# The weighted sum of an attention turned round: exponentials stationary, eight value columns streamed

### What is the reference?

```python
q, k, v = qkv(...)                              # [b, 8 heads, 1024, 8]
attn = jnp.einsum('bhnd,bhmd->bhnm', qn, kn) * scale + bias
attn = jax.nn.softmax(attn, axis=-1)
out = jnp.einsum('bhnm,bhmd->bhnd', attn, v).transpose(0, 2, 1, 3).reshape(b, N, c)
o0, o1 = (out[..., :c // 2], out[..., c // 2:])
out = jnp.concatenate([_lin(o0, proj1_w, proj1_b), _lin(o1, proj2_w, proj2_b)], axis=-1)
```

### What does the change do?

Before, a weighing matmul held 32 padded columns of the values (8 of them in use) stationary and streamed 128 columns of turned exponentials; the result lay channel by query, with its heads 32 rows apart, in two groups of four heads. After, the turned exponentials (128 x 128) are stationary and the 8 value columns are streamed; the result lies query by channel and takes one bank instead of two. The bank that this frees takes the second half of each unit's transposes. The division by the row sums is one VectorE operation for all heads, and the projection is done once, from 64 rows, at the end of the second group; the slot that ended the first group is empty.

```diff
@@ -991,12 +989,12 @@
 
         w_qkv = k.sbuf(ctx, "attn_w_qkv", [C, 3 * C])
         b_qkv = k.sbuf(ctx, "attn_b_qkv", [1, 3 * C])
-        w_proj = k.sbuf(ctx, "attn_w_proj", [P, 2, C])
+        w_proj = k.sbuf(ctx, "attn_w_proj", [C, C])
         b_proj = k.sbuf(ctx, "attn_b_proj", [1, C])
         scales = k.sbuf(ctx, "attn_scales", [P, 1, HEADS])
         ident16 = k.sbuf(ctx, "attn_ident16", [P, P], BF16)
         bias = k.sbuf(ctx, "attn_bias", [P, BIAS_ROWS, W])
-        value = k.sbuf(ctx, "attn_value", [P, TILES, HEADS, LANE])
+        value = k.sbuf(ctx, "attn_value", [P, TILES, HEADS, DIM])
         turned = k.sbuf(ctx, "attn_turned", [P, 2, PAIRS, N], BF16)
         norms = k.sbuf(ctx, "attn_norms", [P, TILES, 2 * HEADS])
         low = k.sbuf(ctx, "attn_low", [P, UNITS])
@@ -1019,8 +1017,8 @@
 
         qk, squares = (logits[:, i, :].rearrange("p (t h d) -> p t h d", t=TILES, d=DIM) for i in range(2))
         ln_squares = logits[:, 1, 0:TILES * C].rearrange("p (t c) -> p t c", c=C)
-        inverse = logits[:, 0, :]
-        spread = logits[:, 1, :].rearrange("p (t h s) -> p t h s", t=TILES, s=LANE)
+        attended = logits[:, 1, 0:TILES * C].rearrange("p (t h d) -> p t h d", t=TILES, d=DIM)
+        attended_tokens = logits[:, 1, 0:TILES * C].rearrange("p (t c) -> p t c", c=C)
         by_expert = logits[0:EXPERTS, 0, :]
         mixed = logits[:, 1, 0:HALF]
         probs, probs_t, act_out = work[:, 0], work[:, 1], work
@@ -1034,6 +1032,8 @@
         front = flat_ps[:, 0:N]
         middle = flat_ps[:, N:N + HALF]
         back = flat_ps[:, N + HALF:2 * N + HALF]
+        values_ps = back[:, 0:HALF]
+        turned_ps = (middle, back[:, HALF:N])
         strip_ps = front.bitcast(BF16).rearrange("p (a n) -> p a n", a=2)
         router_ps = front[:, 0:TILES * EXPERTS].rearrange("p (t e) -> p t e", e=EXPERTS)
         proj_ps = middle.rearrange("p (t c) -> p t c", c=C)
@@ -1354,7 +1354,7 @@
             def score(i, m):
                 h, t = divmod(i, TILES)
                 rows = slice(h % 2 * STRIP, h % 2 * STRIP + STRIP)
-                if i % GROUP:
+                if i:
                     pe.wait_ge(*biased.now(m, i))
                 for half in range(2):
                     last = nc.tensor.matmul(front[:, halves[half]], turned[rows, 0, h // 2, t * P:t * P + P],
@@ -1364,24 +1364,21 @@
             def turn(i, half, m):
                 if half == 0:
                     pe.wait_ge(*probs_ready.now(m, i + 1))
-                    if i % GROUP:
-                        pe.wait_ge(*taken.now(m, 2 * i))
-                else:
-                    pe.wait_ge(*taken.now(m, 2 * i + 1))
+                if i:
+                    pe.wait_ge(*taken.now(m, 2 * i - 1 + half))
                 for j in range(TILES // 2):
                     at = half * TILES // 2 + j
-                    last = nc.tensor.transpose(middle[:, j * P:j * P + P], probs[:, i % 2, at * P:at * P + P],
+                    last = nc.tensor.transpose(turned_ps[half][:, j * P:j * P + P], probs[:, i % 2, at * P:at * P + P],
                                                c["ident"][:])
                 last.then_inc(probs_turned.sem, 1)
 
             def weigh(i, half, m):
                 h, t = divmod(i, TILES)
                 pe.wait_ge(*taken.now(m, 2 * i + half + 1))
-                lane = h % (HEADS // 2) * LANE
                 for n in range(TILES // 2):
                     at = half * TILES // 2 + n
-                    last = nc.tensor.matmul(back[lane:lane + LANE, t * P:t * P + P], value[:, at, h, :],
-                                            probs_t[:, i % 2, at * P:at * P + P],
+                    last = nc.tensor.matmul(values_ps[:, t * C + h * DIM:t * C + h * DIM + DIM],
+                                            probs_t[:, i % 2, at * P:at * P + P], value[:, at, h, :],
                                             start=(at == 0), stop=(at == TILES - 1))
                 last.then_inc(values_ready.sem, 1)
 
@@ -1447,33 +1444,28 @@
                     pe.wait_ge(*turned_ready.now(m))
                     score(0, m)
                 elif unit is not None:
-                    if unit % GROUP < GROUP - 1:
+                    if unit < UNITS - 1:
                         score(unit + 1, m)
                     turn(unit, 0, m)
-                    if unit % GROUP:
+                    if unit:
                         weigh(unit - 1, 1, m)
                     turn(unit, 1, m)
                     weigh(unit, 0, m)
-                elif group is not None:
-                    pe.wait_ge(*spread_made.now(m, group + 1))
+                elif group == 1:
+                    weigh(UNITS - 1, 1, m)
+                    pe.wait_ge(*divided.now(m))
                     k.settle(pe)
                     for j in range(TILES):
-                        last = nc.tensor.transpose(front[:, j * P:j * P + P],
-                                                   spread[:, j].rearrange("p h s -> p (h s)"), c["ident"][:])
-                    last.then_inc(inverse_turned.sem, 1)
-                    weigh((group + 1) * GROUP - 1, 1, m)
-                    pe.wait_ge(*out_taken.now(m, group + 1))
+                        last = nc.tensor.transpose(front[0:C, j * P:j * P + P], attended_tokens[:, j, :], c["ident"][:])
+                    last.then_inc(out_turned.sem, 1)
+                    pe.wait_ge(*out_taken.now(m))
                     for j in range(TILES):
-                        last = nc.tensor.matmul(proj_ps[:, j, :], channels[:, j * P:j * P + P], w_proj[:, group, :],
-                                                start=True, stop=(group == 1))
-                        if group == 0:
-                            last = nc.tensor.matmul(proj_ps[:, j, :], c["ones"][0:1, :], b_proj[:],
-                                                    start=False, stop=True)
+                        nc.tensor.matmul(proj_ps[:, j, :], channels[0:C, j * P:j * P + P], w_proj[:],
+                                         start=True, stop=False)
+                        last = nc.tensor.matmul(proj_ps[:, j, :], c["ones"][0:1, :], b_proj[:], start=False, stop=True)
                     last.then_inc(projected.sem, 1)
-                    if group == 0:
-                        score(GROUP, m)
-
-                        pe.wait_ge(*joined.now(m, 1))
+                elif group == 0:
+                    pass
                 elif q == TOKENS_SLOT:
                     pe.wait_ge(*renormed.now(m))
                     k.settle(pe)
@@ -1654,11 +1646,13 @@
                         act.wait_ge(*probs_turned.now(m, 2 * unit + half + 1))
                         if unit >= 2:
                             act.wait_ge(*values_ready.now(m, 2 * (unit - 2) + half + 1))
-                        nc.scalar.activation(probs_t[:, unit % 2, halves[half]], middle,
+                        nc.scalar.activation(probs_t[:, unit % 2, halves[half]], turned_ps[half],
                                              ACT.Copy).then_inc(taken.sem, 1)
-                elif group is not None:
-                    act.wait_ge(*inverse_turned.now(m, group + 1))
-                    nc.scalar.activation(inverse, front, ACT.Copy).then_inc(inverse_ready.sem, 1)
+                elif group == 1:
+                    act.wait_ge(*out_turned.now(m))
+                    nc.scalar.activation(channels[0:C, :], front[0:C, :], ACT.Copy).then_inc(out_taken.sem, 1)
+                elif group == 0:
+                    pass
                 elif q == TOKENS_SLOT:
                     square(1, stage[:, :, 0, :], m)
                     square(2, stage[:, :, 1, :], m)
@@ -1849,16 +1843,16 @@
                     window = bias[:, first:first + H, :].rearrange("p u j -> p (u j)")
                     v_.tensor_tensor_reduce(logits[:, unit % 2, :], front, window, -1.0, HUGE,
                                             ALU.add, ALU.min, low[:, unit:unit + 1]).then_inc(biased.sem, 1)
-                elif group is not None:
-                    heads = slice(group * HEADS // 2, (group + 1) * HEADS // 2)
-                    dve.wait_ge(*probs_ready.now(m, (group + 1) * GROUP))
-                    step.then(v_.reciprocal(row_inv[:, :, heads], row_sum[:, :, heads]))
-                    v_.tensor_copy(spread, over(row_inv[:, :, heads], LANE)).then_inc(spread_made.sem, 1)
-                    dve.wait_ge(*inverse_ready.now(m, group + 1))
-                    dve.wait_ge(*values_ready.now(m, 2 * (group + 1) * GROUP))
-                    v_.tensor_tensor(channels[:], back, inverse, ALU.mult).then_inc(out_taken.sem, 1)
-                    dve.wait_ge(*projected.now(m, group + 1))
+                elif group == 1:
+                    dve.wait_ge(*probs_ready.now(m))
+                    step.then(v_.reciprocal(row_inv[:], row_sum[:]))
+                    dve.wait_ge(*values_ready.now(m))
```

(27 more changed lines are left out.)

### What does the profiler show before the change?

One profiled execution on the slowest core, in us unless ns is written; L12 is line 12 of the kernel. 1 busy time (PEld: TensorE's weight loads), 2 busy tenths in 40 slices (PEclk: granted clock), 3 DMA queues, 4 the chain that ended last, 5 costly groups with the idle time before them and its releaser, 6 DMA issues. The chain is left out here.

```text
span 17484.4 us, 164357 instructions
## 1 busy us (share of the span) xinstructions
PE 12451.9 (71%) x49944; PEld 6648.9 (38%) x49944; DVE 11835.1 (68%) x14835; ACT 4789.1 (27%) x7486; POOL 10401.8 (59%) x10841
## 2 busy tenths in 40 slices
PE   7777776766666676666666666676666665899987
PEld 4334343333334333433343334333433342455542
DVE  2356775677567656765776577657765777899975
ACT  3223332222222222222222222222222223222235
POOL 0356676777777777777777777777777774000012
PEclk9777877876777677777777777777777777999988
DMA  1122332233223222322232233223322331000000
GB/s 44 34 66 61 82 87 56 73 96 81 60 77 91 76 62 77 96 71 64 78 96 68 66 82 96 63 66 84 96 63 66 87 93 42 5 1 1 1 6 17
DMA packets 792047, 1106.71 MB, mean 63 GB/s; under 512 B 479968, under 2 KB 587713, under 8 KB 790285
## 3 DMA queue, kind: packets, MB, share of 16 engines
q0 software_dynamic: 440320, 864.71, 18.7%
q1 hardware_dynamic: 350824, 231.19, 5.8%
HBM read 1048.17 MB, written 49.00 MB: 63 GB/s over the span
## 5 line engine op out<-in xcount | busy, mean ns | idle before, releaser
L1943 DVE TENSOR_TENSOR def_patches<-def_patches,def_sums_ps 128x1344 f32<-128x1344 f32 (+3 forms) x1408 | 1974.7, 1402 | 2605.8 <-DMA def_patches<-def1b_table,def_index 738.1
L1201 POOL DMA_INDIRECT def_patches<-def2a_table,def_index x3136 | 3000.9, 957 | 1200.3 <-issue 938.0
L1201 POOL DMA_INDIRECT def_patches<-def2b_table,def_index x3136 | 2978.7, 950 | 1022.8 <-issue 934.0
L1383 PE MATMUL pre_ps<-pre_work,attn_value 128*32 128x128 f32 x18432 | 3186.7, 330 | 0.0
L1945 DVE TENSOR_REDUCE def_sums_ps<-def_patches 128x336 f32<-128x1344 f32 (+3 forms) x1408 | 3093.7, 2197 | 48.5
L1383 PEld LDWEIGHTS pre_ps<-pre_work,attn_value 128*32 128x32 f32 x18432 | 2232.7, 132 | 743.8 <-issue 548.4
L1360 PE MATMUL pre_ps<-attn_turned 64*128 64x512 bf16 x2304 | 842.5, 452 | 2286.1 <-DVE attn_low L1850 2093.3
L1373 PE MATMUL pre_ps<-ident,pre_work 128*128 128x128 f32 x9216 | 1985.0, 353 | 644.5 <-ACT pre_work L1650 606.9
L1650 ACT ACTIVATE pre_work<-pre_logits,attn_low 128x1024 f32<-128x1024 f32 x1152 | 1320.1, 1146 | 3672.8 <-DVE attn_low L1850 3672.3
L1657 ACT ACTIVATE pre_work<-pre_ps 128x512 f32<-128x512 f32 x2304 | 1375.9, 597 | 3287.6 <-PE pre_ps L1373 3278.6
L1850 DVE CUSTOM_DVE_ANT_0 pre_logits<-pre_ps,attn_bias 128x1024 f32<-128x1024 f32 x1152 | 1410.5, 1224 | 875.3 <-PE pre_ps L1360 372.8
(11 more groups left out here) (339 smaller groups left out, 13542.4 us busy)
## 6 DMA issues: line engine op xcount, KB each, us to landing
attn_bias<-bias_windows SPq DMA_DIRECT2D x576, 240.0 KB
def_patches<-def2a_table,def_index POOLq DMA_INDIRECT x3136
def_patches<-def2b_table,def_index POOLq DMA_INDIRECT x3136
def_patches<-def1a_table,def_index POOLq DMA_INDIRECT x1600
def_patches<-def1b_table,def_index POOLq DMA_INDIRECT x1600
def_patches<-def0a_table,def_index POOLq DMA_INDIRECT x576
def_patches<-def0b_table,def_index POOLq DMA_INDIRECT x576
def_stage<-mid_normed SPq DMA_DIRECT2D x34, 256.0 KB
```

The source lines that it names most:

```text
L1201: nc.gpsimd.indirect_dma_start(patches[:, n % BUFFERS, (t - first) * s.patch:(t - first + 1) * s.patch], None, v.table[:], bass.IndirectOf ...
L1383: last = nc.tensor.matmul(back[lane:lane + LANE, t * P:t * P + P], value[:, at, h, :], probs_t[:, i % 2, at * P:at * P + P], start=(at == ...
L1943: step.then(v_.tensor_tensor(corners, corners, over(shares, one), ALU.mult))
```

### How long did it take before?

| what | value |
|---|---|
| time, median of 3 runs | 17466.56 us (17454.75 to 17469.5) |
| profiled execution, its own time | 17486.21 us |
| span of the profile | 17484.4 us |
| PE busy | 12451.9 us (71%) |
| DVE busy | 11835.1 us (68%) |
| POOL busy | 10401.8 us (59%) |
| ACT busy | 4789.1 us (27%) |
| mean granted clock of TensorE | 0.788 |
| weighing matmuls (L1383) | 18432 instructions, 3186.7 us busy, mean 330 ns |
| turns of the exponentials (L1373) | 9216 instructions, 1985.0 us busy, mean 353 ns |
| gathers of POOL (L1201), wait put down to issue | 3222.0 us over 10455 times |
| the same, waits on VectorE's combining (L1949) | 248.3 + 178.9 us |

### What was expected?

GpSimd's gathers were taken to bound about 2000 to 14000 us, TensorE the first image; losses of 130, 40 and 50 less 45 given back made +175 us, so 17640 us, range 17435 to 17840 (slower 0.62).

### Faster or slower?

The edit cost 0.98% of the run time.

The changed kernel takes 17633.7 us (median of 4 runs, 17624.5 to 17644.11) against 17463.44 us beside it: a ratio of 1.0098, with a 95% interval of 1.0081 to 1.0116. It is about 170 us slower, and its profile has a span of 17642.2 us, 157.8 more than before.

A forecast was written before the change was run, and what follows sets the result against it.

The forecast's parts named there:

- The clock, predicted from one stretch: First image: 64-column matmuls behind 128-column loads ran at clock 0.50, and eight columns stream less still, so the clock may be lost.
- nothing is won at the same clock: Weighing: eight instructions took about 1.0 us at full clock, and 128-column loads need about as much.
- The unit's time: First image: 2 x 2.1 + 2 x 1.05 + 0.85 makes 7.15 us per unit, 3.1 more than before.
- The 2.1: Estimated us for eight new weighing instructions at clock 0.50, from a short matmuls' pair of 0.61 us.
- The warm stretches: First image: allowed for when 198 us over 64 units, less 30 of hidden bias waits, was set at 130.
- the predicted 130 less some 15: First image: 130 us lost to longer units; about 15 us saved there by removing one of two group ends.
- The end of a group: One of two group ends removed: about 15 us in the first image, later mostly hidden.
- Where the rest was lost: Beyond the first image: about 40 us in the second image, 50 in the steady stage with colder TensorE.
- the gathers set the pace: About 2000 to 14000 us: GpSimd's gathers with issue fill about 97%; tenths of a us per unit move nothing.
- later group ends and smoother gathers: Part of the 45 us that group ends and smoother gathers were to give back.
- the wait for one bank: In each attention unit, a wait counted among what the change removes; no separate size given.

### Why was the prediction right, and which of its steps were not?

**The main cause** is TensorE's granted clock in the opening of the program. Eight-column streams behind 128-column weight loads leave it at 0.50 where it had been 0.91, so that an attention unit (one head, 128 queries) in the first image takes 5.97 us instead of 4.05, although at equal clock the new form is no longer (0.96 against 1.06 us for half a unit's weighing at full clock, 1.72 against 1.92 at 0.50). The opening is the part of the program (up to 2784 us in the new kernel) in which the first four images pass, before the steady stage, where GpSimd's gathers set the pace; the first image lost 75 us, the second 23, the third and fourth 58. Two runs show the clock's part from both sides. With the old weighing left as it was and only its streams cut to 8 columns in seven of eight key tiles, the first image's clock fell from 0.91 to 0.51 and a kernel with less work took 17519.38 us against 17465.47 before. With eight instructions of 512 streamed columns added to each unit of the new form, their result thrown away, the clock in the first image rose to 1.00, and the unit's own work took 3.8 us of a unit instead of 5.97.

**The clock, predicted from one stretch, was right.** The prediction read off a stretch of 64-column matmuls, busy 4.00 of 4.00 us at a clock of 0.50, that still shorter streams would leave the clock low. They did: 200.00 of 200.00 us busy at 0.50 in the first image. The Trainium skill (TensorE: Matmul & The Clock Gate, "What's actually happening") says that the gate follows how busy the engine has been. Busy in the sense of a profile's busy column it was not here: the engine was busy throughout and had the lower clock.

**That nothing is won at the same clock was right of the pace and wrong of the whole.** The prediction took 128-column loads to cost as much as the old streams of 128 columns. They do: within a half's weighing the instructions start 213 ns apart in both kernels at a clock of 0.50, and 110 ns before and 112 ns after at full clock, so the loads by themselves are not the loss. But half a unit's weighing is 0.10 us shorter at full clock and 0.20 us at 0.50, and the next turn starts 0.21 us behind the last weighing instruction's start where it had been 0.35 (both at 0.50). TensorE's work of a whole new unit takes 3.20 us at full clock, where the old unit's took 3.76 of its 4.05; what the opening would have gained at that clock was not measured.

**The unit's time was too long.** The prediction summed 7.15 us from twice a half's weighing of 2.1, twice four turns of 1.05 and scores of 0.85. Measured was 5.97. In the new kernel the weighing takes 1.56 us to the next turn's start (371.05 to 372.61) and four turns 0.92 to the next weighing's (370.13 to 371.05). The 2.1 was the term most mis-sized: it was estimated from a pair of short matmuls of another shape (0.61 us), although the step above, that the loads cost what the old streams had, would have given the old 1.84 us at most. By 1.92 us more per unit, 64 units would lose 123 us; from the first bias pass to the last the image grew by 66 (from 312.08 to 378.35), as most pauses for a new window of the bias stayed near 7.9 us in both kernels and one group end was gone. The warm stretches that the prediction allowed for did not come: none of the weighing halves that the trace holds whole up to 600 us ran at the upper level. So the first image cost 75 us and not the predicted 130 less some 15.

**The end of a group was sized well.** The slot that ended the first group of four heads, now empty, went from 21.4 us between two bias passes (250.22 to 271.61) to 7.8 (286.80 to 294.61) in the first image: 13.6 us won, against 15 predicted.

**Where the rest was lost was wrong.** The prediction had 40 us in the second image and 50 in the steady stage. Measured were 23 and 0.3, and 58 in the third and fourth image, which the prediction had left out. These two are laid into the last 128 slots of the opening, more than one of their 88 steps to a slot, and TensorE holds them up more: its clock there fell from 0.80 to 0.59, it was busy 1143.92 of 1397.80 us after and 956.47 of 1339.90 before, and VectorE's waits for score matmuls grew from 56.3 to 90.5 us. That TensorE's time makes the whole loss there is argued, not shown; the other runs fit it. With the old weighing's streams cut to 8 columns TensorE was busy 961 us there and the loss was 10 us; with the new form's score matmuls issued two and three times it was busy 1242 and 1327 us and lost 104 and 163, and with the eight long thrown-away instructions per unit 1402 us and 232, though a unit of the first image took 7.68 us with these and with the threefold scores alike. In the steady stage the gathers set the pace, as predicted (their busy time and some 0.3 us of issue each add up to nearly 98% of a stretch of 2000 us, where the prediction wrote 97%): 1556 of them ran in 2000 us against 1561, though TensorE's clock fell from 0.76 to 0.60.

**So the sum was near for partly wrong reasons.** The predicted time, 17640 us, lies 6 us from the measured 17633.7. The clock was foreseen, but so small a distance is luck: the first image, the second and the steady stage were put too high, and the third and fourth image's missing 58 us made up for it, together with some 30 us that the prediction took as given back by later group ends and smoother gathers and that no run shows.

**The second bank won nothing.** With both halves of the turns put back into one bank the kernel took 17637.46 us, and a unit the same 5.97 us. The prediction had counted the wait for one bank among what the change removes; the copy of 0.60 us that the turn would wait for lies behind 1.56 us of weighing.

### What carries over to other kernels?

Swapping the operands of a matmul so that a few columns stream behind a full weight load can keep each instruction's pace at a given clock and still lose, because here it changed the clock at which all of TensorE's other instructions ran; look for the granted clock of a stretch whose streams are as short before doing it. In the stage that another engine paced, the change cost 0.3 us, and the bill came in the opening, where the first images have no such pace: compare the n-th instance of an operation that both kernels run, and the loss shows its place. A sum that comes out right is no proof of its terms.

### What did the runs show of the hardware?

- Not every added stream raised the clock. In the first image, four more bf16 score instructions of 512 columns per unit (2048 columns) left it at 0.50, the old weighing's sixteen instructions of 128 columns put between the new ones (2048 columns) left it at 0.50, and eight fp32 instructions of 512 columns put there instead (4096 columns) raised it to 1.00. Whether their number, their length or the fewer added loads did it was not separated.
- At the same clock, a 128-column fp32 weight load with 8 streamed columns behind it kept the pace of a 32-column load with 128: one instruction in 213 ns in both at 0.50, in 112 and 110 ns at full clock.
- A TensorE that the profile shows busy in 200.00 of 200.00 us ran at a clock of 0.50 in one kernel and 1.00 in another.
- At a clock of 0.50 and with 8 streamed columns behind each, fp32 weight loads followed each other in 53 ns with 32 columns (the second starts at 302.21 and the eighth at 302.53 us in the old kernel with narrow streams) and in 213 ns with 128 (371.05 and 372.33 in the new kernel). The Trainium skill (TensorE: Matmul & The Clock Gate, "LDWEIGHTS (loading the stationary operand)") has a load's time follow its columns; 4 times the time for 4 times the columns agrees.
